# One graph's first product moved ahead of the previous graph's attention, in the last two turns of a 16-graph kernel

**Profiler page.** How to read it: one execution, slowest core, us unless ns; L and a number is a source line. 1 busy time by engine, 2 the same in 40 slices (tenths; PEclk the granted TensorE clock), 3 DMA queues, 4 the chain that set the end, 5 groups by cost and what they waited for, 6 DMA issues and landing times.

```text
span 438.0 us, 7499 instructions
## 1 busy us (share of the span) xinstructions
PE 427.0 (97%) x2669; PEld 385.3 (88%) x2669; DVE 347.0 (79%) x919; ACT 280.5 (64%) x565; POOL 193.1 (44%) x159
## 2 busy tenths in 40 slices
PE   7999999999999999999999999999999999999893
PEld 7889899898988989899898989989898898989793
DVE  3778698796969879697896969879696987968785
ACT  5584675767757586675758657576775758656262
POOL 4163454625436363444626435462543636321211
PEclk9999999999999999999999999999999999999998
DMA  7713105023050411406032050602305051100102
GB/s 244 271 50 104 42 1 190 4 71 122 2 192 1 147 47 50 143 0 194 1 97 96 12 182 1 189 5 65 130 0 193 1 138 56 48 1 1 50 0 96
DMA packets 15732, 35.47 MB, mean 81 GB/s; under 512 B 1744, under 2 KB 3024, under 8 KB 15696
## 3 DMA queue, kind: packets, MB, share of 16 engines
q1 hardware_dynamic: 15120, 34.48, 24.0%
q10 hardware_dynamic: 576, 0.52, 0.4%
HBM read 26.61 MB, written 8.39 MB: 80 GB/s over the span
## 4 chain that ended last, share of the span: by engine, by line
PE 94%; DVE 2%; DMA 1%; issue 1%; ACT 1%; DVEq 0%; POOLq 0%; POOL 0%
PE psum L310 20%; PE psum L303 20%; PE psum L370 20%; PE psum L289 10%; PE psum L354 10%; PE psum L261 6%; PE psum L381 3%; PE psum L265 3%; DMA adj<-in_adj_t 1%; DVE u L596 1%; PE psum L242 0%; DVE r L693 0%; DVE x1t_l L743 0%; PE psum L388 0%; DVE stats L699 0%
## 5 line engine op out<-in xcount | busy, mean ns | idle before, releaser
L772 POOL TENSOR_TENSOR adj_l<-adj,adj_h 128x512 fp32r<-128x512 f32 x56 | 72.1, 1299 | 117.5 <-ACT adj_h L464 117.5
L370 PE MATMUL psum<-v_h,wgt_h 128*128 128x258 f32 x256 | 72.4, 283 | 0.0
L370 PE MATMUL psum<-v_l,wgt_h 128*128 128x258 f32 x256 | 72.3, 282 | 0.0
L370 PE MATMUL psum<-v_h,wgt_l 128*128 128x258 f32 x256 | 72.2, 282 | 0.0
L543 ACT ACTIVATE wgt<-psum,c_key 128x512 f32<-128x512 f32 x64 | 43.7, 683 | 24.2 <-PE psum L303 24.2
L583 DVE TENSOR_TENSOR t_l<-psum,t_h 128x512 fp32r<-128x512 f32 x32 | 22.0, 691 | 46.8 <-ACT t_h L468 46.8
L802 POOL TENSOR_TENSOR x1b<-x,bv 128x1024 f32<-128x1024 f32 x16 | 38.2, 2387 | 45.0 <-DVE u L596 43.8
L310 PE MATMUL psum<-adj_h,x_h 128*128 128x512 f32 x128 | 51.2, 400 | 0.1
L537 ACT ACTIVATE wgt_h<-wgt 128x512 fp32r<-128x512 f32 x64 | 40.2, 628 | 16.2 <-DVE wgt L684 16.2
L310 PE MATMUL psum<-adj_h,x_l 128*128 128x512 f32 x128 | 50.0, 391 | 0.0
L303 PE MATMUL psum<-x1t_l,y_h 128*128 128x512 f32 x128 | 50.0, 391 | 0.0
(11 more groups left out here) (89 smaller groups left out, 1133.7 us busy)
## 6 DMA issues: line engine op xcount, KB each, us to landing
adj<-in_adj_t SPq DMA_DIRECT2D x64, 256.0 KB, 5.6
xin<-in_x SPq DMA_DIRECT2D x15, 512.0 KB, 6.4
out<-yout SPq DMA_DIRECT2D x15, 512.0 KB, 3.0
xin<-in_x ACTq DMA_DIRECT2D x4, 128.0 KB, 5.8
wq_f<-in_wq_bq SPq DMA_DIRECT2D x1, 258.0 KB, 5.3
w_f<-in_w SPq DMA_DIRECT2D x1, 256.0 KB, 3.8
wk_f<-in_wk SPq DMA_DIRECT2D x1, 256.0 KB, 4.2
wv_f<-in_wv_t SPq DMA_DIRECT2D x1, 256.0 KB, 5.8
```

The costliest lines, as they stand in the source:

```text
L370: last = nc.tensor.matmul(psum[:, Q_BANK[q], 0:VCOLS], st[:, k, q * P:(q + 1) * P], mv[:, k, :], start=(k == 0 and n == 0), stop=(k == BLO ...
L772: nc.gpsimd.tensor_tensor(adj_l[:, k, :], adj[:, m % RING, k, :], as32(adj_h[:, k, :]), ALU.subtract).then_inc(adjl_out, 1)
```

**Timings so far.**

| what | us |
|---|---|
| median of three runs | 441.44 |
| the profiled execution's own time | 439.98 |
| its span in the profile | 438.0 |
| TensorE busy | 427.0 (97%) |
| TensorE weight loads busy | 385.3 (88%) |
| DVE busy | 347.0 (79%) |
| ACT busy | 280.5 (64%) |
| POOL (GpSimd) busy | 193.1 (44%) |
| TensorE's part of the chain that ended last | 94% |
| 12 Y products of graph 14 (the chain: 1.36 + 0.45 + 0.45 + 0.45) | 2.71 |
| 24 O products of graph 14 | 2.87 |
| 8 transposes of graph 14 | 0.87 |

**Task.**

```python
# x: (16, 512, 256), adj: (16, 512, 512), float32
def reference(x, adj, L0_gnn_kernel, Wq_w, Wq_b, Wk_w, Wk_b, Wv_w, Wv_b):
    t = einsum('bnm,bmf->bnf', adj, x)
    out = relu(einsum('bnf,fd->bnd', t, L0_gnn_kernel))
    mask = (sum(x != 0, axis=-1, keepdims=True) > 0)
    x = layernorm(x + out * mask)
    query, keyt, value = x @ Wq_w.T + Wq_b, x @ Wk_w.T + Wk_b, x @ Wv_w.T + Wv_b
    weight = adj * exp(einsum('bqd,bkd->bqk', query, keyt))
    weight = weight / sum(weight, axis=2, keepdims=True)
    return layernorm(x + einsum('bqk,bkd->bqd', weight, value))
```

**Modification.** In turn 14 TensorE makes O(15) between Y(14) and V(14), then V(14), S(14), X1T(15), and then A(14) in the order by keys that A(15) already had. Y(15) is written to banks 0 and 1 in place of 4 and 5, so that it waits for the exponentials of graph 14 in place of its u. On DVE the r and statistics of graph 15 come before the low part of V(14), and its x1 before the weights of graph 14; on ACT its two shares of x1(15) come between the exponentials of graph 14; the low part of X1T(15) comes before u(14). On POOL the two powers of graph 15 come ahead of those of graph 13. The turns up to 13 keep their order.

```diff
+        def y_bank(m):
+            return T_BANK if is_last(m) else Y_BANK
...
             def make_y(m):
...
-                reach(pe, u_out, m - 1, 4, 2)
+                if is_last(m):
+                    reach(pe, exp_out, m - 1, 4, 4)
+                else:
+                    reach(pe, u_out, m - 1, 4, 2)
...
             def make_v(m):
                 reach(pe, u_out, m - 1, 4, 4)
                 for k in range(BLOCKS):
                     rows = slice(k * P, (k + 1) * P)
+                    if k == 2 and is_last(m + 1):
+                        reach(pe, r_out, m + 1, 2, 2)
...
             def make_o(m):
...
-                reach(pe, vl_out, m - 1, 2, 2)
+                if is_last(m):
+                    reach(pe, x1tl_out, m - 1, 2, 2)
+                else:
+                    reach(pe, vl_out, m - 1, 2, 2)
...
             def make_x1t(m, half):
+                if is_last(m):
+                    reach(pe, vl_out, m - 1, 2, 2)
                 reach(pe, x1_out, m, 2, half + 1)
...
             def turn(m):   # TensorE
...
+                    if is_last(m + 1):
+                        make_o(m + 1)
                     make_v(m)
                     make_scores(m)
-                if exists(m + 1):
+                if exists(m + 1) and not is_last(m + 1):
...
                     make_o(m + 1)
-                if is_last(m):
+                if is_last(m + 1):
+                    make_x1t(m + 1, 0)
+                    make_x1t(m + 1, 1)
+                if is_last(m) or is_last(m + 1):
                     make_attention(m, range(BLOCKS), (0, 1))
                     make_attention(m, (0, 1), (2, 3))
                     make_attention(m, (2,), (2, 3))
                     make_attention(m, (3,), (2, 3))
                 elif exists(m):
-                    for q in range(3):
+                    for q in range(BLOCKS):
                         make_attention(m, (q,))
-                    if exists(m + 2):
-                        make_attention(m, (3,))
...
-                elif exists(m + 1):
+                elif exists(m + 1) and exists(m + 2):
                     make_x1t(m + 1, 0)
-                    if not exists(m + 2):
-                        make_attention(m, (3,), (0,))
                     make_x1t(m + 1, 1)
-                    if exists(m + 2):
-                        make_t(m + 2, 1)
-                    else:
-                        make_attention(m, (3,), range(1, BLOCKS))
+                    make_t(m + 2, 1)
...
             def turn(m):   # ACT
...
                         nc.scalar.activation(wgt[:, k, :], psum[:, S_BANK[k], :], ACT.Exp,
                                              bias=c_key[:, k:k + 1]).then_inc(exp_out, 1)
+                        if is_last(m + 1) and k < 2:
+                            scale_x1(m + 1, k)
                         if k:
                             split_weights(k - 1)
...
-                if after:
+                if after and later:
                     scale_x1(m + 1, 0)
                     scale_x1(m + 1, 1)
...
# DVE: add_input, normalise_first and split_x1t are the lines L690 to L705,
# L706 to L719 and L741 to L744 of before, taken out as functions
+                if is_last(m + 1):
+                    add_input(m + 1)        # behind both y_l
                 if finish:
                     find_variances(m - 1, (0, 1))
...
+                if is_last(m + 1):
+                    normalise_first(m + 1)  # behind both v_l
                 if finish:
                     find_shift(m - 1, 0)
                     find_shift(m - 1, 1)
...
-                if after:
...
+                if after and later:
+                    add_input(m + 1)
+                    normalise_first(m + 1)
+                if is_last(m + 1):
+                    split_x1t(m + 1)        # behind the weights, ahead of u
...
             def turn(m):   # POOL
...
+                if is_last(m + 1):
+                    find_first_deviation(m + 1, 0)
+                    find_first_deviation(m + 1, 1)
                 if exists(m - 1):
...
-                if exists(m + 1):
+                if exists(m + 1) and exists(m + 2):
                     find_first_deviation(m + 1, 0)
                     find_first_deviation(m + 1, 1)
```

More of the change, by code:

```diff
@@ L260, in add_high @@
                     for w in (wqk_h, wqk_l):
-                        nc.tensor.matmul(psum[:, Y_BANK[fo], :], w[:, c, fo * P:(fo + 1) * P], x1t_h[:, c, :],
+                        nc.tensor.matmul(psum[:, y_bank(m)[fo], :], w[:, c, fo * P:(fo + 1) * P], x1t_h[:, c, :],
                                          start=(c == 0 and w is wqk_h), stop=False)
                 def add_low(fo, c):
-                    return nc.tensor.matmul(psum[:, Y_BANK[fo], :], wqk_h[:, c, fo * P:(fo + 1) * P], x1t_l[:, c, :],
+                    return nc.tensor.matmul(psum[:, y_bank(m)[fo], :], wqk_h[:, c, fo * P:(fo + 1) * P], x1t_l[:, c, :],
                                             start=False, stop=(c == CHUNKS - 1))
-                reach(pe, u_out, m - 1, 4, 2)
+                if is_last(m):
+                    reach(pe, exp_out, m - 1, 4, 4)
+                else:
+                    reach(pe, u_out, m - 1, 4, 2)
                 for c in range(CHUNKS):
@@ L523, in turn @@
                         reach(act, y_mm, m, 2, fo + 1)
-                        nc.scalar.activation(y_h[:, fo, :], psum[:, Y_BANK[fo], :], ACT.Identity,
+                        nc.scalar.activation(y_h[:, fo, :], psum[:, y_bank(m)[fo], :], ACT.Identity,
                                              bias=y_bias[:, fo:fo + 1]).then_inc(yh_out, 1)
@@ L619, in find_shift, with add_input @@
                                                ALU.mult, ALU.mult).then_inc(shift2_out, 1)
+            def add_input(m):
+                for half in range(2):
+                    blocks = slice(2 * half, 2 * half + 2)
+                    reach(dve, o_mm, m, 2, half + 1)
+                    nc.vector.scalar_tensor_tensor(r[:, blocks, :].rearrange("p k f -> p (k f)"),
+                                                   psum[:, O_BANK[half], :], 0.0,
+                                                   xin[:, (m) % 2, blocks, :].rearrange("p k f -> p (k f)"),
+                                                   ALU.max, ALU.add).then_inc(r_out, 1)
+                    reach(dve, r_out, m, 2, half + 1)
+                    for k in (2 * half, 2 * half + 1):
+                        nc.vector.bn_stats(stats1[:, k, :], r[:, k, :])
+                    dve.drain()
+                    for k in (2 * half, 2 * half + 1):
+                        last = nc.vector.bn_aggr(mv1[:, k, :], stats1[:, k, :])
+                    last.then_inc(mv1_out, 1)
+                    reach(dve, mv1_out, m, 2, half + 1)
+                    nc.vector.tensor_scalar(var1[:, blocks], mv1[:, blocks, 1], EPS, None, ALU.add).then_inc(var1_out, 1)
@@ new lines, in split_x1t, with normalise_first @@
+            def split_x1t(m):
+                for c in range(CHUNKS):
+                    reach(dve, x1th_out, m, 2, c + 1)
+                    nc.vector.tensor_tensor(x1t_l[:, c, :], psum[:, X1T_BANK[c], :], as32(x1t_h[:, c, :]),
+                                            ALU.subtract).then_inc(x1tl_out, 1)
+            def normalise_first(m):
+                reach(dve, xsum_out, m, 1, 1)
+                reach(dve, x1b_out, m - 1, 1, 1)
+                for half in range(2):
+                    blocks = slice(2 * half, 2 * half + 2)
+                    reach(dve, rstd1_out, m, 2, half + 1)
+                    nc.vector.scalar_tensor_tensor(mrstd1[:, blocks], x_sum[:, blocks], 0.0, rstd1[:, blocks],
+                                                   ALU.is_gt, ALU.mult).then_inc(mrstd1_out, 1)
+                    reach(dve, mrstd1_out, m, 2, half + 1)
+                    k = 2 * half
+                    nc.vector.scalar_tensor_tensor(shift1[:, k + 1:k + 2], mv1[:, k + 1, 0:1], -1.0,
+                                                   mrstd1[:, k + 1:k + 2], ALU.mult, ALU.mult).then_inc(shift1_out, 1)
+                    nc.vector.tensor_scalar(x1[:, k, :], r[:, k, :], mv1[:, k, 0:1], mrstd1[:, k:k + 1],
+                                            ALU.subtract, ALU.mult).then_inc(x1_out, 1)
@@ L655, in turn @@
                         reach(dve, yh_out, m, 2, fo + 1)
-                        nc.vector.scalar_tensor_tensor(y_l[:, fo, :], psum[:, Y_BANK[fo], :], y_bias[:, fo:fo + 1],
+                        nc.vector.scalar_tensor_tensor(y_l[:, fo, :], psum[:, y_bank(m)[fo], :], y_bias[:, fo:fo + 1],
                                                        as32(y_h[:, fo, :]), ALU.add, ALU.subtract).then_inc(yl_out, 1)
+                if is_last(m + 1):
+                    add_input(m + 1)
                 if finish:
@@ L739, in turn @@
                     split_t(m + 2, 0)
[L740 to L744, removed]
+                if after and later:
```

(1 more changed line is left out.)

**Outcome.** The edit saved 0.54% of the run time.

The changed kernel takes 437.69 us (median of eight runs, 437.31 to 438.81) against 440.66 us for the kernel before in its runs beside it (eight runs, 439.65 to 442.19). The ratio is 0.9946, with a 95% interval of 0.9931 to 0.9961: faster by 0.54%. Executions of one kernel fall into two groups whose spans lie some 1.5 us apart (the changed kernel: six at 435.5 to 435.8 us, two at 437.0; the kernel before, beside the experiments: most at 437.6 to 438.1, some at 439.1 to 439.5), every profile here is of the shorter group, and a median moves with the number of longer ones in it.

A forecast was written before the change was run, and what follows sets the result against it. TensorE, at full clock, was taken to bound the kernel; with the waits for u and X1T gone, V(15) starts 2.4 us earlier, so 441.4 less 2.4 gives 439.0 us, likely 437.6 to 440.6.

The forecast's parts named there:

- u of graph 14 runs beside Y(15): In turn 14: u hides behind Y(15), which lasts 2.7 us against 1.7 for u.
- The sum: Whole kernel: 441.4 less 2.4 gives 439.0 us, likely 437.6 to 440.6.
- 2.7 us of idle TensorE: First Y(14) to first V(15) product: 26.0 us, products 23.3; largest idle piece 1.41 us, Y(15) waiting for u.
- a small new wait: At the third V block: it waits 0.1 to 0.3 us for r.
- the forecast's line of 0.5%: Whole kernel: faster by over 0.5% had chance 0.52, within 0.5% 0.43, slower by over 0.5% 0.05.
- The attention's end: End of the attention before Y(15): near 411.6 us.
- the first V(15) product, forecast at 414.4: Start of V(15): near 414.4 us, 2.4 us earlier, with what follows it unchanged.
- The price: DVE's list: graph 15's r and statistics, about 3.8 us, and x1, another 1.7, stand ahead of graph 14's weights.
- the first weight: On DVE: starts 1.5 us later after its score, split by 405.2, each later key some 0.5 us in hand.
- The way to a slower kernel that the forecast named: Interleaved x1 work holds DVE and ACT back over 2.7 us in sum: about 442.5 us; slower by over 0.5%: 0.05.
- the waits for u and for X1T: At Y(15): both should go; the wait for u was 1.41 us, that for X1T got no size of its own.
- the 5.8 us of attention behind the moved transposes: Before Y(15): its operands are made during 5.8 us of attention, so the wait for X1T should go.

**Why the prediction was right, and what it left out.**

**The main cause.** Before, two waits stood in the way of Y(15), a product of the last graph. Its PSUM banks were the attention's, so its first product waited 1.41 us until DVE (VectorE) had read the attention of graph 14 out of them, which is the instruction u; and its seventh and later products needed the low part of X1T (the transposed input of Y), which DVE made only behind u. The change gave Y(15) banks that were free and put the low part ahead of u. Those two edits alone, with everything else as before, took 437.77 us (ratio 0.9951, 0.9935 to 0.9967) and shortened the stretch from the first Y(14) to the first V(15) product by 2.08 us, out of 2.28 us for the whole change. Either of them alone shortened it by 0.01 and 0.04 us: with the banks alone TensorE idled the same 1.41 us, six products later and for the low part; with the order alone it idled 1.78 us for u. The same stretch one turn earlier differs by 0.03 us between the profiles, so the two single edits gave nothing that can be told from zero.

**Which products can hide the rest of u.** With both edits u of graph 14 runs beside Y(15), as forecast. In the changed kernel DVE makes u from 411.96 to 413.62 us while TensorE makes Y(15), and V(15), which does need the attention's banks, is not held. The Trainium skill ("PSUM — Partial Sum Buffer", the section on PSUM bank collisions) asks that PSUM be guarded by semaphores per bank and quadrant, not per address. That is the kind of wait that held Y(15) here, and the way out was another bank. A guard by address would have held it too: Y writes all 512 columns of its bank, and u reads 256 of them. No run here shows what a missing guard would do.

**The sum: right in size, the level off.** The forecast was 2.4 us off the time, from 2.7 us of idle TensorE in a 26.0 us stretch, less a small new wait. The stretch became 2.28 us shorter and the profiled execution's span 2.2 us. Of the 2.7 us only 1.64 is idle time in the profile's own count; the rest is products that show as longer behind a wait, and most of that came back too. The median fell by 2.97 us, from 440.66 to 437.69, more than the 2.4 us of the ratio: four of the eight times before lie above 441 us, and only two of the eight after lie above 438. The forecast time of 439.0 us was 1.3 us too high, since it started from a median of three, 441.44 us; that 437.69 is still in the range of 437.6 to 440.6, and that the ratio of 0.9946 passes the forecast's line of 0.5%, which lies inside the interval, owes something to luck. The attention's end, forecast near 411.6 us, came at 411.8, and the first V(15) product, forecast at 414.4, at 414.55.

**The price: right in kind, smaller in one place.** O shares its PSUM banks with the third and fourth V blocks, so with O moved ahead of V the third block has to wait until DVE has read O (the instruction r). The forecast had it wait 0.1 to 0.3 us: the weight load there waited 0.35 us, and the next product came 0.55 us after the pair before it had begun, where 0.23 to 0.24 us is usual, so about 0.3 us late. It had DVE begin the first weight (exponential times adjacency) 1.5 us later after its score than before. In fact the multiply began 1.39 us after the first score's exponential had begun (402.60 against 401.21 us); before it was 0.72 us (398.58 against 397.86). So it slipped by 0.67 us and not 1.5, partly because DVE's two shares of x1 took 1.2 us (401.29 to 402.46) in place of the 1.7 reckoned: the wait for POOL between them, 0.2 us before, was gone. Where the rest of the difference lies wasn't worked out. The first low weight was finished at 404.95 us and the attention began at 406.09 us; in the chain its 48 products took 5.74 us, as before (5.76). The way to a slower kernel that the forecast named, an attention running at the pace of DVE and ACT, did not occur.

**What it left out.** The forecast named the waits for u and for X1T and opened both, but took one idle total for the whole change and did not say that neither wait is worth anything without the other, nor which part of the change earns it; and it credited the 5.8 us of attention behind the moved transposes with making X1T ready in time. That move was not needed for it. With the transposes in their old place inside the attention the low part, put ahead of u, ended at 412.33 us and was asked for at about 412.9. The move of O, the reordered attention and the earlier r and x1, by themselves, made the stretch 0.22 us shorter and left the time as it was (439.69 us against 439.69, ratio 0.9998, 0.9983 to 1.0012). On top of the two edits they add 0.20 us. That 0.20 us shows in the stretch and not in the medians (437.69 us with the move, 437.77 without). The moves take out the gaps around the transposes (before, the weight loads waited 0.35 us for DVE's x1 at the first and 0.17 us for ACT's) and pay about 0.3 us for r at the third V block.

**What each edit is worth depends on the others.** With O moved, adding the new banks for Y(15) still gave nothing (the stretch was 25.84 us, against 25.80 for the move alone), but adding the order on DVE, the low part ahead of u, gave 0.72 us (25.08): u of the first two blocks, all that Y(15) waits for, then ended at 412.81 us and nothing stood behind it. In the old place of O the same edit gave nothing, because there the low part itself was made later, up to 412.33 to 412.39 us, and pushed u back. The last step to 23.74 us then belongs to the banks: 1.34 us. Taken out of the finished kernel one at a time, the banks cost 1.34 us and the order 2.10 us. Those two add up to 3.44 us of a gain of 2.28, which is what two locks on one door look like.

**What to carry to other kernels.**

When one engine is held by a wait, look up when its next operand would have come had that wait not been there: in this case the operand came from the same engine, queued behind the very work that was waited for, and opening one wait moved the idle time six products on without shortening it. Put first on the producing engine what the bottleneck needs first, and give the early product a bank that nobody is still reading. Before moving a whole stage to fill a hole, try the few lines that touch the waits in front of the product that came late; here they had nine tenths of the gain.

**What the runs showed of the hardware.**

A wait costs TensorE more than the idle time shown. Six Y products without a wait in front took 1.36 us in the chain; behind a wait for u they took 1.64 us (the changed kernel with the old banks) and 1.65 us (the kernel before with only the order on DVE changed). In the changed kernel the first Y(15) product starts at 411.67 us, while the last attention product is still in the pipe until 411.83, and the second follows 0.23 us after it; in the kernel before the first started at 413.40 us with nothing before it in the pipe and the second came 0.34 us after it. The overlap of 0.16 us, by ends that the profile models, and the 0.11 us together make the 0.28. So 1.06 us of idle became 1.34 us of stretch when the changed kernel got its old banks back.

DVE idled 0.26 to 0.28 us between the last reciprocal and the first u in the four kernels that have the low part of X1T behind u (the kernel before; the banks alone; O moved alone; the change with the low part last). In the other four the first u followed without a gap. The profile names the reciprocal as releaser, though the first u needs only the first of the four. Why is left open.
